# Four PSUM banks instead of two for the second attention's turns, and three kinds of VectorE work moved behind the next step's centring

## The chip, the cores and the metric

The kernel runs on one core of one Trainium2 chip. The metric is the device time of one execution in microseconds, lower is better. TensorE (PE) multiplies, VectorE (DVE), ScalarE (ACT) and GpSimd (POOL) do the elementwise work, and SyncE issues most transfers. The engines run side by side, each through its own list of instructions in order, and wait for one another with semaphores. TensorE writes into PSUM, which has 8 banks of 128 x 512 float32 here.

## The reference

Two layers, each with a cross attention and a feed-forward block, on 4 images of 512 tokens of width 512. The change lies in the second layer's attention and in the routing that follows it.

```python
x = x + _L0_xattn_ref(_layernorm(x), ctx, ...)
x = x + _L0_ffn_ref(_layernorm(x), ...)
x = x + _L1_xattn_ref(_layernorm(x), ctx, ...)
x = x + _L1_ffn_ref(_layernorm(x), ...)

def _L1_xattn_ref(q, latent_kv, Wq, Wkv_expand, Wout):
    qp = q @ Wq.T
    k, v = jnp.split(latent_kv @ Wkv_expand.T, 2, axis=-1)
    ...
    scores = jnp.einsum('bhqd,bhkd->bhqk', qh, kh) * inv_sqrt_d
    scores = jnp.where(causal, scores, jnp.finfo(scores.dtype).min)
    attn = jax.nn.softmax(scores, axis=-1)
    out = jnp.einsum('bhqk,bhkd->bhqd', attn, vh)
    ...
    return out @ Wout.T

def _L1_ffn_ref(x, w_router, w_gate, w_up, w_down, ...):
    logits = xf @ w_router.T
    top_vals, top_idx = jax.lax.top_k(logits, K)
    w_tok = jax.nn.softmax(top_vals.astype(jnp.float32), axis=-1)
    order = jnp.argsort(e_flat)
    ...
```

The last block sends each token to 4 of 64 experts; an expert takes up to 64 tokens, in the order of the tokens.

## The kernel before

Float32 products are made of three passes: each operand is split into a high part (a rounded copy, made by ScalarE, names ending in `_hi`) and a low part (what is left, a subtraction on VectorE, `_lo`), and `three_pass` (L114) multiplies high by high, low by high and high by low.

One hand-written list, `plan` (`main_plan`, L366), sets the order of the work. Each engine walks through the same list and issues what falls to it at each entry, so that moving an entry, or giving an engine's share an entry of its own, moves instructions on that engine. The second attention is 32 steps (4 images x 8 tiles, `step(t)`, L407), with the end of the feed-forward block (`ending`) and the routing of the image before (`routing`) laced in. An entry has a kind and an image b. For TensorE these are:

- `x`: four transposes of normalised input; `q`: 12 matmuls that make one of four query groups; `s`: scores; `p`: transposes of probabilities; `vv`: the value table (L1192); `o`: a value product; `y`: the output projection of one of four tiles.
- `rx`: transposes of a routed tile; `rl`: logits of two tiles (L1240); `rc`: the rank product, which counts earlier tokens of each expert (L1251); `rt`: the table product (L1264).

What `x`, `q`, `p`, `vv`, `o` and the four routing kinds compute goes into a "turn", one PSUM bank of the two in `tb`, taken in rotation. `own_bank` (L1082) lets TensorE wait until the turn two before has been read for the last time (`FREED`: for most kinds by VectorE's low part, for `rl` by the search for the indices, for `rt` by the addition to the tables). `bank(u)` (L760) gives the bank of an entry. The other banks are `sc` (2, scores) and `acc` (4, `y` of the four tiles; before the attention the sums of the feed-forward block, behind it the shared expert).

VectorE does at a step t: `center` of the scores of tile t+2 (L1661: row maximum, subtraction), the low part of p(t), `soft_sum` (L1672), the low parts of x, q and o, `res` (the residual, L1878) and `r_stats`. For routing it does at `rl` the choice (`choose`, L1680: the largest values, their indices, the one-hot mask `r_hot`), at `rc` the ranks (`rank`, L1715), at `r_w` the weights (`weigh`, `slot_columns`), at `rt` nothing and at `tab` the addition to the tables. GpSimd multiplies the probabilities by the reciprocal sums (L1025), adds the chosen masks up (L1032, L1037), on which `rc` waits, and makes the payload of the table (L1048, L1054), on which `rt` waits.

For one half image the chain is: `rl` on TensorE, choice on VectorE, mask on GpSimd, `rc` on TensorE, ranks and weights on VectorE, payload on GpSimd, `rt` on TensorE.

Behind the last image's routing, 64 experts run in 32 pairs; their weights are fetched ahead into 7 slots, and each slot is filled again once its expert is done.

```python
            def own_bank(u):
                n = TURNS[u]
                if n >= 2:
                    pe.wait_ge(*FREED[ORDER[n - 2]])
                return bank(u)
```

## Time and profile before

| | us |
|---|---|
| median of 3 runs | 1533.3 |
| lowest, highest | 1531.48, 1534.61 |
| the profiled execution | 1530.52 |
| its span, first to last instruction | 1528.7 |
| TensorE busy in the span | 1417.0 (93%) |
| VectorE busy | 678.5 (44%) |
| ScalarE busy | 395.9 (26%) |
| GpSimd busy | 406.1 (27%) |

The profile is that of one execution. The busy share is an average over stages of different kind: first the whole first layer, then the second attention, the end of routing and the experts. Busy times overlap, since the engines work side by side. A matmul's duration is modelled and longer than the distance to the next one.

### The profile page before, as it was taken

How to read it: one execution, taken by the hardware profiler on the slowest of the kernel's cores; microseconds unless marked ns; L12 is line 12 of the kernel's file. 1: busy time of each engine (PE TensorE's matmuls, PEld its weight loads, DVE VectorE, ACT ScalarE, POOL GpSimd, SP SyncE). 2: the span in 40 equal slices, each digit the busy share in tenths (PEclk: the TensorE clock that was granted, in tenths of full speed). 3: DMA queues.
4: the chain of work that ended last, by engine and by line, in shares of the span. 5: the costliest groups of instructions: out<-in, count | busy, mean ns of one | idle time of the engine just before them, and what ended most of it. 6: DMA issues, size and time to landing. Idle time of an engine off the chain costs nothing.

```text
span 1528.7 us, 18149 instructions
## 1 busy us (share of the span) xinstructions
PE 1417.0 (93%) x6912; PEld 1008.3 (66%) x6912; DVE 678.5 (44%) x1279; ACT 395.9 (26%) x703; POOL 406.1 (27%) x459
## 2 busy tenths in 40 slices
PE   6989999999999999999995888787999999999997
PEld 5668888888888888887773677676444444444444
DVE  3456776765435225225339777673311111111127
ACT  3323333334322212213323343331211111111110
POOL 1001111112215216216324343342222222222215
PEclk9999999998999999989998999998999999999999
DMA  8942222434221001001112231347399999999998
GB/s 253 354 138 66 84 79 79 129 111 121 73 82 55 1 28 56 1 28 42 56 49 98 101 111 56 131 148 290 132 362 397 396 392 397 398 397 398 397 396 312
DMA packets 113205, 274.90 MB, mean 180 GB/s; under 512 B 19552, under 2 KB 36960, under 8 KB 113120
## 3 DMA queue, kind: packets, MB, share of 16 engines
q1 hardware_dynamic: 92784, 232.05, 41.1%
q10 hardware_dynamic: 13456, 25.43, 4.4%
q0 software_dynamic: 6880, 16.26, 4.2%
q8 instruction: 56, 0.92, 0.2%
q14 instruction: 29, 0.24, 0.0%
HBM read 232.02 MB, written 41.68 MB: 179 GB/s over the span
## 4 chain that ended last, share of the span: by engine, by line
PE 75%; DVE 11%; issue 4%; ACT 2%; POOL 1%; DMA 1%; DVEq 0%; ACTq 0%; POOLq 0%
PE sc L1309 10%; PE tb L116 7%; PE tb L118 7%; PE tb L117 7%; PE acc L116 6%; PE acc L118 6%; PE acc L117 6%; PE acc L1333 5%; PE acc L1287 5%; PE sc L118 3%; PE sc L117 3%; PE sc L116 3%; PE acc L1283 2%; PE tb L1091 1%; DVE e_ht L1916 1%
## 5 line engine op out<-in xcount | busy, mean ns | idle before, releaser
L964 POOL TENSOR_TENSOR f_h_lo<-f_h,f_h_hi 128x512 fp32r<-128x512 f32 x64 | 82.7, 1292 | 310.1 <-ACT f_h_hi L1555 310.1
L1913 DVE TENSOR_TENSOR e_h<-e_sg,sc 128x384 f32<-128x384 f32 x32 | 17.7, 554 | 236.3 <-PE sc L1309 236.3
L1827 DVE TENSOR_TENSOR f_h<-f_relu 128x512 f32<-128x512 f32 x64 | 53.8, 841 | 140.9 <-ACT f_relu L1551 135.7
L116 PE MATMUL tb<-f_xt_hi,up_hi 128*128 128x512 f32 x256 | 104.9, 410 | 2.2 <-DVE a_kbd L1856 2.2
L118 PE MATMUL tb<-f_xt_lo,up_hi 128*128 128x512 f32 x256 | 103.4, 404 | 0.0
L117 PE MATMUL tb<-f_xt_hi,up_lo 128*128 128x512 f32 x256 | 103.2, 403 | 0.0
L116 PE MATMUL acc<-dn_hi,f_h_hi 128*128 128x512 f32 x256 | 100.0, 391 | 0.5 <-POOL f_h_lo L964 0.5
L111 POOL TENSOR_TENSOR e_carriers<-ident 1x1 f32<-1x1 f32 x62 | 23.3, 376 | 288.7 <-ACT e_y L1636 284.7
L118 PE MATMUL acc<-dn_lo,f_h_hi 128*128 128x512 f32 x256 | 99.7, 389 | 0.0
L117 PE MATMUL acc<-dn_hi,f_h_lo 128*128 128x512 f32 x256 | 99.6, 389 | 0.0
L1333 PE MATMUL acc<-e_wd,e_ht 128*64 128x512 f32 x384 | 89.4, 600 | 8.1 <-DVE e_ht L1916 8.1
L1309 PE MATMUL sc<-e_wg,e_xgt 128*64 128x384 f32 x512 | 88.3, 487 | 3.8 <-DMA e_wu<-in_L_ffn_w_up 2.9
L1555 ACT CAST f_h_hi<-f_h 128x512 fp32r<-128x512 f32 x64 | 39.8, 621 | 188.1 <-PE acc L118 133.1
L1309 PE MATMUL sc<-e_wu,e_xgt 128*64 128x384 f32 x512 | 88.1, 486 | 0.0
L996 POOL TENSOR_TENSOR z_probs<-z_probs,z_rc 128x512 f32<-128x512 f32 x32 | 34.4, 1076 | 179.9 <-DVE z_rc L1781 179.9
L1309 PEld LDWEIGHTS sc<-e_wg,e_xgt 128*64 128x64 f32 x512 | 37.2, 137 | 56.5 <-issue 52.2
L1551 ACT ACTIVATE f_relu<-tb 128x512 f32<-128x512 f32 x64 | 38.2, 597 | 130.2 <-PE tb L118 130.1
L1309 PEld LDWEIGHTS sc<-e_wu,e_xgt 128*64 128x64 f32 x512 | 37.7, 137 | 44.8 <-issue 40.7
L1636 ACT ACTIVATE e_y<-acc,e_sweight 128x512 f32<-128x512 f32 x30 | 20.6, 687 | 155.2 <-PE acc L1333 155.2
L1025 POOL TENSOR_TENSOR a_probs<-a_probs,a_rc 128x512 f32<-128x512 f32 x32 | 33.4, 1045 | 102.9 <-DVE a_rc L1678 102.9
L116 PEld LDWEIGHTS tb<-f_xt_hi,up_hi 128*128 128x128 f32 x256 | 50.7, 198 | 13.5 <-DVE a_kbd L1856 3.0
L1333 PEld LDWEIGHTS acc<-e_wd,e_ht 128*64 128x64 f32 x384 | 24.7, 136 | 50.8 <-issue 36.6
(277 smaller groups left out, 3362.0 us busy)
## 6 DMA issues: line engine op xcount, KB each, us to landing
e_wd<-in_L_ffn_w_down SPq DMA_DIRECT2D x64, 768.0 KB, 18.9
e_wg<-in_L_ffn_w_gate SPq DMA_DIRECT2D x64, 768.0 KB, 17.9
e_wu<-in_L_ffn_w_up SPq DMA_DIRECT2D x64, 768.0 KB, 20.3
v_d<-f_v ACTq DMA_DIRECT2D x16, 512.0 KB, 4.7
z_v_raw<-v_d SPq DMA_DIRECT2D x64, 128.0 KB, 2.7
o_part<-sums_d SPq DMA_DIRECT2D x16, 512.0 KB, 9.8
sums_d<-zero_row ACTq DMA_DIRECT2D x1, 4352.0 KB, 16.4
f_wq<-in_L_xattn_Wq SPq DMA_DIRECT2D x16, 256.0 KB, 4.7
```

The source lines that it names most:

```text
L116: pe.matmul(out, l_hi, r_hi, start=first, stop=False)
L117: pe.matmul(out, l_lo, r_hi, start=False, stop=False)
L118: return pe.matmul(out, l_hi, r_lo, start=False, stop=last)
L964: pool.tensor_tensor(h_lo[:, c % 2, :], h_f[:, :], h_hi[:, c % 2, :].bitcast(F32), ALU.subtract)\
L996: pool.tensor_tensor(pr, pr, rc0[:, n % 2, :].unsqueeze(2).to_broadcast([P, HH, L]), ALU.mult)\
L1025: pool.tensor_tensor(pr, pr, rc[:, n % 2, :].unsqueeze(2).to_broadcast([P, GH, L]), ALU.mult)\
L1287: mm = pe.matmul(out, ws[:, k, i * P:(i + 1) * P], rxt[b][:, k, :], start=(k == 0), stop=(k == KT - 1))
L1309: mm = pe.matmul(out[c, 0:EI], xgt[:, q % 2, k, c], weights[(2 * q + j) % NSLOT][:, k, :], start=(k == 0), stop=(k == KT - 1))
L1333: mm = pe.matmul(yb[c, :], ht[:, t, c], wd[(2 * q + j) % NSLOT][:, t, :], start=(t == 0), stop=(t == IT - 1))
L1551: act.activation(relu[:, :], bank(u), ACT.Relu).then_inc(t_act, 1)
L1555: act.copy(h_hi[:, c % 2, :], h_f[:, :]).then_inc(h_hi_done, 1)
L1827: dve.tensor_tensor(h_f[:, :], relu[:, :], relu[:, :], ALU.mult).then_inc(h_done, 1)
```

## The change

Three things change.

**Banks.** From the last feed-forward sum (`f_sum`) to the last projection (`y`) turns rotate through four banks, the two of `tb` and `acc` 2 and 3. `own_bank` waits for the last user of the same bank, now mostly the turn four before; the first user of `acc` 2 or 3 waits for all feed-forward sums. The projection keeps `acc` 0 and 1: tile st uses `acc` st % 2 and waits for the residual of tile st - 2. Behind the attention there are two banks again.

**Query low parts.** VectorE's share of `q` becomes an entry of its own, `ql`, in the next step behind its `s`, that is, behind the centring (except for the first two and the last query group of image 0 and the last of image 1, which stay where they were).

**Choice, ranking, weights.** VectorE's and GpSimd's share of `rl` becomes `pick`, and VectorE's share of `rc` becomes `rank`, each in the next step behind its centring (and behind `ql`). `r_w` moves one step on, to just ahead of `rt`. In the last two half images, behind the attention, the order of VectorE stays as it was. TensorE's order stays the same everywhere.

```diff
@@ def step(t)
-        n = t - M - 6
-        if n >= 0 and n % M < ST and n % HALF == 1:
-            out.append(("tab", n // M, n % M // HALF))
+        b, r = divmod(t - 1, M)
+        if 0 <= b < LAST and t != M:
+            out += [("ql", b + 1, i) for i, lag in enumerate((3, 4, 6, 7)) if r == lag]
+        out += [("ql", 0, 2)] if t == -1 else []
+        for lag, kind in ((6, "tab"), (5, "rank"), (4, "pick")):
+            n = t - M - lag
+            if n >= 0 and n % M < ST and n % HALF == 1:
+                out.append((kind, n // M, n % M // HALF))
...
@@ def routing(g)
-        for lag, kinds in ((1, ("r_stats",)), (5, ("rt",)), (4, ("r_exp", "rc", "r_w")), (3, ("rl",)), (2, ("rx",))):
+        for lag, kinds in ((1, ("r_stats",)), (5, ("r_w", "rt")), (4, ("r_exp", "rc")), (3, ("rl",)), (2, ("rx",))):
...
-        TURNS, FREED, HIGH = {}, {}, {}
+        TURNS, FREED, HIGH, BANK, LAST_USE, users = {}, {}, {}, {}, {}, {}
+        banks, wide = (tb[:, 0, :], tb[:, 1, :], acc[:, 2, :], acc[:, 3, :]), 2
...
             if u[0] in ACT_FREES + DVE_FREES + ("rl", "rt"):
+                n = sum(BANK[v] < wide for v in TURNS) if wide == 2 else len(TURNS)
+                BANK[u] = n % wide
+                LAST_USE[u] = users.get(BANK[u])
+                users[BANK[u]] = u
...
+            if u == ("f_sum", LAST, ST - 1):
+                wide = 4
+            if u == ("y", LAST, ST - 1):
+                wide = 2
...
             def own_bank(u):
-                n = TURNS[u]
-                if n >= 2:
-                    pe.wait_ge(*FREED[ORDER[n - 2]])
+                if LAST_USE[u] is not None:
+                    pe.wait_ge(*FREED[LAST_USE[u]])
+                elif BANK[u] >= 2:
+                    pe.wait_ge(sum_done, NB * ST)
                 return bank(u)
...
@@ def project(b, st)
-                if b == 0:
+                if b == 0 and st < 2:
                     pe.wait_ge(wq_lo_done, 2 * KT)
                     pe.wait_ge(sum_done, LAST * ST + st + 1)
                 else:
-                    pe.wait_ge(res_done, NT + (b - 1) * ST + st + 1)
+                    pe.wait_ge(res_done, NT + b * ST + st - 1)
...
@@ def shared(n)
+                elif n == 0:
+                    pe.wait_ge(res_done, NT + NT)
+                    pe.wait_ge(sh_ld, 48)
                 else:
-                    pe.wait_ge(res_done, NT + LAST * ST + 2 + n)
-                    pe.wait_ge(sh_ld, 48)
+                    pe.wait_ge(*FREED[users[n + 1]])
...
@@ VectorE
-                elif kind in SPLIT:
+                elif kind in SPLIT and kind != "q" or kind == "ql":
+                    u = ("q",) + u[1:] if kind == "ql" else u
...
-                elif kind == "rl":
-                    choose(u)
+                elif kind == "pick":
+                    choose(("rl",) + u[1:])
...
-                elif kind == "rc":
-                    rank(u)
+                elif kind == "rank":
+                    rank(("rc",) + u[1:])
```

On GpSimd the share of `rl` (the masks) likewise goes to `pick`.

The new order at three places. First TensorE at step 0, where the first turns fall into new banks; `a_p_done` counts the probabilities that GpSimd has finished, `a_xn` the normalised input, and `head_ld3` is the name printed for the counter of VectorE's last reads. Before:

```order
L1184 MATMUL tb<-ident,a_probs 128x128 [waits a_p_done,head_ld3]
L1184 MATMUL tb<-ident,a_probs 128x128 x3
L1091 MATMUL tb<-ident,a_xl 128x128 [waits head_ld3,a_xn]
L1091 MATMUL tb<-ident,a_xl 128x128 x3
L1192 MATMUL tb<-a_wkv,a_lat 64x512 [waits head_ld3]
L1192 MATMUL tb<-a_wkv,a_lat 64x512
```

After the change:

```order
L1201 MATMUL tb<-ident,a_probs 128x128 [waits a_p_done,head_ld3]
L1201 MATMUL tb<-ident,a_probs 128x128 x3
L1108 MATMUL acc<-ident,a_xl 128x128 [waits f_sum_done,a_xn]
L1108 MATMUL acc<-ident,a_xl 128x128 x3
L1209 MATMUL acc<-a_wkv,a_lat 64x512 [waits f_sum_done]
L1209 MATMUL acc<-a_wkv,a_lat 64x512
```

The order is the same; the transposes of x and the value table write to `acc` and wait for the feed-forward sums in place of a last read by VectorE.

Second VectorE around step 4, in image 0. Before:

```order
L1843 TENSOR_TENSOR f_y<-f_y,f_xr 128x512
L1664 TENSOR_REDUCE a_mx<-sc 128x8
L1668 TENSOR_TENSOR a_probs<-sc,a_mx 128x512
L1815 TENSOR_TENSOR a_ot_lo_931<-tb,a_ot_hi 128x512
L1815 TENSOR_TENSOR a_ot_lo_932<-tb,a_ot_hi 128x512
L1815 TENSOR_TENSOR a_pt_lo<-tb,a_pt_hi 128x4x128
L1674 TENSOR_REDUCE a_sm<-a_probs 128x8
L1678 RECIPROCAL a_rc<-a_sm 128x8
L1815 TENSOR_TENSOR a_q_lo<-tb,a_q_hi 128x512
L327 BN_STATS a_x_bn<-a_xl 128x6 x2
```

After the change:

```order
L1863 TENSOR_TENSOR f_y<-f_y,f_xr 128x512
L1683 TENSOR_REDUCE a_mx<-sc 128x8
L1687 TENSOR_TENSOR a_probs<-sc,a_mx 128x512
L1835 TENSOR_TENSOR a_q_lo<-acc,a_q_hi 128x512
L1835 TENSOR_TENSOR a_ot_lo_931<-tb,a_ot_hi 128x512
L1835 TENSOR_TENSOR a_ot_lo_932<-tb,a_ot_hi 128x512
L1835 TENSOR_TENSOR a_pt_lo<-acc,a_pt_hi 128x4x128
L1693 TENSOR_REDUCE a_sm<-a_probs 128x8
L1697 RECIPROCAL a_rc<-a_sm 128x8
L327 BN_STATS a_x_bn<-a_xl 128x6 x2
```

The low part of the query group (`a_q_lo`, of step 3) now stands behind the centring of step 4, and that of step 4 is gone from the end of its step; the low parts of two value products and of one turn of probabilities stay where they were.

Third VectorE at steps 12 and 13 of image 1's attention, where the first half of image 0 is routed. Before:

```order
L334 BN_AGGR r_x_mv<-r_x_bn 128x2
L1687 MAX r_top<-tb 128x8 x2
L1690 MAX_INDEX r_idx<-r_top,tb 128x8 x2
L1691 TENSOR_TENSOR r_e<-r_top 128x8
L1694 CAST r_idxf<-r_idx 128x8
L1701 TENSOR_TENSOR r_hot<-r_eid,r_idxf 128x512
L1664 TENSOR_REDUCE a_mx<-sc 128x8
L1668 TENSOR_TENSOR a_probs<-sc,a_mx 128x512
L1815 TENSOR_TENSOR a_pt_lo<-tb,a_pt_hi 128x4x128
L1674 TENSOR_REDUCE a_sm<-a_probs 128x8
L1678 RECIPROCAL a_rc<-a_sm 128x8
L327 BN_STATS a_x_bn<-a_xl 128x6 x2
```

After the change:

```order
L1683 TENSOR_REDUCE a_mx<-sc 128x8
L1687 TENSOR_TENSOR a_probs<-sc,a_mx 128x512
L1835 TENSOR_TENSOR a_q_lo<-acc,a_q_hi 128x512
L1706 MAX r_top<-acc 128x8 x2
L1709 MAX_INDEX r_idx<-r_top,acc 128x8 x2
L1710 TENSOR_TENSOR r_e<-r_top 128x8
L1713 CAST r_idxf<-r_idx 128x8
L1720 TENSOR_TENSOR r_hot<-r_eid,r_idxf 128x512
L1835 TENSOR_TENSOR a_pt_lo<-tb,a_pt_hi 128x4x128
L1693 TENSOR_REDUCE a_sm<-a_probs 128x8
L1697 RECIPROCAL a_rc<-a_sm 128x8
L327 BN_STATS a_x_bn<-a_xl 128x6 x2
```

The choice (`MAX` to `r_hot`) stood ahead of the centring (`a_mx`, `a_probs`); it now stands behind it and behind the low part of a query group.

## Rows read from the trace of the kernel before

**Rows 1.** Stages: from:to and length in us, busy PE, PEld, DVE, ACT, POOL, PEclk, DMA, GB/s.

```profile
805.67:865.43 59.76, 39.26 (x175) 28.03 (x175) 50.19 (x91) 21.02 (x39) 25.00 (x25) 0.86 0.34 122
865.43:890.10 24.67, 22.60 (x127) 19.01 (x127) 20.13 (x40) 10.45 (x18) 6.76 (x13) 1.00 0.29 95
890.10:954.60 64.50, 54.28 (x314) 45.17 (x313) 46.99 (x109) 24.35 (x42) 23.59 (x41) 0.95 0.19 64
954.60:1017.50 62.90, 54.26 (x305) 44.32 (x304) 43.63 (x99) 21.21 (x38) 22.68 (x39) 0.95 0.30 105
1017.50:1047.45 29.95, 20.56 (x109) 16.88 (x110) 16.46 (x47) 6.95 (x14) 11.96 (x18) 0.77 0.56 198
...
1099.50:1500.00 400.50, 389.44 (x1864) 173.37 (x1866) 66.50 (x109) 51.78 (x88) 89.89 (x121) 1.00 1.01 386
```

**Rows 2.** Waits of PE from 804 to 1048: who, for whom, total us, times, longest.

```profile
PE tb L1251 <- issue: 5.7, 3, 1.9
PE tb L1192 <- DVE a_pt_lo L1815: 4.9, 1, 4.9
PE tb L1184 <- DVE r_tabs L1742: 4.5, 2, 2.5
...
PE tb L1184 <- DVE r_idx L1690: 1.8, 2, 1.2
```

**Rows 3.** Waits of DVE from 809 to 868, same columns.

```profile
DVE a_q_lo L1815 <- ACT a_q_hi L1531: 4.4, 2, 2.3
...
DVE a_pt_lo L1815 <- ACT a_pt_hi L1531: 1.3, 1, 1.3
```

**Rows 4.** Timeline of DVE in image 0: start, us, instruction, idle time ahead in brackets.

```profile
823.48 1.00 DVE L362 TENSOR_SCALAR f_y<-f_y,f_y_mv,f_y_rs 128x512 f32<-128x512 f32 x2
...
829.14 2.95 DVE L362 TENSOR_SCALAR f_y<-f_y,f_y_mv,f_y_rs 128x512 f32<-128x512 f32 x2
...
846.40 0.69 DVE L1815 TENSOR_TENSOR a_q_lo<-tb,a_q_hi 128x512 fp32r<-128x512 f32 x1 [2.07 <-ACT a_q_hi L1531]
```

**Rows 5.** Timeline of PE, steps 8 to 17, same columns.

```profile
863.90 0.40 PE L116 MATMUL tb<-a_pt_hi,a_vb_hi 128*128 128x512 f32 x1
...
895.21 0.50 PE L116 MATMUL tb<-a_xt_hi,a_wq_hi 128*128 128x512 f32 x1 [0.65 <-DVE a_ot_lo L1815]
...
898.11 1.89 PE L1240 MATMUL tb<-r_wr,r_xt 128*128 128x64 f32 x16
...
904.93 0.19 PE L1251 MATMUL tb<-r_seen,r_ones 128*128 128x64 bf16 x1 [1.89 <-issue]
...
913.65 1.96 PE L1264 MATMUL tb<-r_payload,r_slothot 128*64 128x128 f32 x16
...
920.85 0.66 PE L1184 MATMUL tb<-ident,a_probs 128*128 128x128 f32 x4 [2.54 <-DVE r_tabs L1739]
...
938.54 1.26 PE L1091 MATMUL tb<-ident,a_xl 128*128 128x128 f32 x8 [1.26 <-DVE r_tabs L1742]
```

**Rows 6.** Timeline of DVE at the first choice.

```profile
901.61 0.32 DVE L1687 MAX8 r_top<-tb 128x8 f32<-128x64 f32 x2
...
902.57 0.69 DVE L1701 TENSOR_TENSOR r_hot<-r_eid,r_idxf 128x512 f32<-128x512 f32 x1
903.18 0.68 DVE L1664 TENSOR_REDUCE a_mx<-sc 128x8 f32<-128x512 f32 x1
...
904.50 0.68 DVE L1815 TENSOR_TENSOR a_pt_lo<-tb,a_pt_hi 128x512 fp32r<-128x512 f32 x1
```

**Rows 7.** Instruction groups of POOL, 804 to 1048: busy us, mean ns, idle before.

```profile
L1025 POOL TENSOR_TENSOR a_probs<-a_probs,a_rc 128x512 f32<-128x512 f32 x30 | 31.3, 1045 | 90.6 <-DVE a_rc L1678 90.6
...
L1032 POOL TENSOR_TENSOR r_mask<-r_hot 128x256 f32<-128x256 f32 x6 | 4.3, 723 | 17.9 <-DVE r_hot L1701 17.9
...
L1037 POOL TENSOR_TENSOR r_mask<-r_mask 128x128 bf16<-128x128 f32 x6 | 2.7, 454 | 0.5
```

**Rows 8.** One stretch, columns as in rows 1.

```profile
900.00:913.70 13.70, 9.80 (x48) 7.99 (x47) 12.68 (x37) 4.41 (x8) 8.80 (x16) 0.75 0.29 91
```

More of the change, by code:

```diff
@@ L433, in step @@
             out += [("q", b + 1, i) for i, lag in enumerate((3, 4, 6, 7)) if r == lag]
-        out += {-2: [("q", 0, 2), ("a_scale", 1, 1)], -1: [("q", 0, 3), ("a_scale", 1, 2), ("a_scale", 1, 3)]}.get(t, [])
+        out += {-2: [("q", 0, 2), ("a_scale", 1, 1)], -1: [("q", 0, 3), ("ql", 0, 3), ("a_scale", 1, 2), ("a_scale", 1, 3)],
+                M - 1: [("ql", 1, 3)]}.get(t, [])
         if b >= 1 and r < ST:
@@ L507, in main_plan @@
     plan += [("r_scale", LAST, 2), ("res", LAST, 3), ("r_stats", LAST, 3), ("rx", LAST, 2), ("rl", LAST, 0), ("unit", 0),
-             ("r_scale", LAST, 3), ("rx", LAST, 3), ("r_exp", LAST, 0), ("rc", LAST, 0), ("r_w", LAST, 0), ("unit", 1),
-             ("rl", LAST, 1), ("rt", LAST, 0), ("tab", LAST, 0), ("unit", 2), ("r_exp", LAST, 1), ("rc", LAST, 1),
-             ("r_w", LAST, 1), ("unit", 3), ("rt", LAST, 1), ("tab", LAST, 1), ("slots",), ("unit", 4), ("unit", 5), ("xg", 0)]
+             ("r_scale", LAST, 3), ("pick", LAST, 0), ("rx", LAST, 3), ("r_exp", LAST, 0), ("rc", LAST, 0),
+             ("rank", LAST, 0), ("r_w", LAST, 0), ("unit", 1), ("rl", LAST, 1), ("pick", LAST, 1), ("rt", LAST, 0),
+             ("tab", LAST, 0), ("unit", 2), ("r_exp", LAST, 1), ("rc", LAST, 1),
+             ("rank", LAST, 1), ("r_w", LAST, 1), ("unit", 3), ("rt", LAST, 1), ("tab", LAST, 1), ("slots",), ("unit", 4), ("unit", 5), ("xg", 0)]
     unit = 6
@@ L760, in bank @@
         def bank(u):
-            return tb[:, TURNS[u] % 2, :]
+            return banks[BANK[u]]
         block = ctx.enter_context(nc.Block())
@@ L1885, in _ @@
                         dve.memset(seen[:, 0, :], 0.0).then_inc(seen_done, 1)
-                elif kind == "rl":
-                    choose(u)
+                elif kind == "pick":
+                    choose(("rl",) + u[1:])
                 elif kind == "r_w":
```

6 lines of the change are left out of this document (2 added, 4 removed), and 2 rows, old and new, of the table between.

## The prediction

> **What bounds the kernel now.** I read the stages first [rows 1]. In the expert stage the DMA queues are full (1.01 of 16 engines from 1099.50 us on) and TensorE is busy 389 of 400 us; it starts once the routing of the last image has ended, so what is won before it is kept and nothing is won in it. The second attention, 805.67 to 1047.45 us, is the loose part: over its five stages TensorE is busy 191 of 242 us, VectorE 177. In image 0 (805.67 to 865.43) VectorE is the fuller one, 50.2 of 59.8 us; it carries the end of the feed-forward block as well. In images 1 and 2 TensorE is busy 54.3 of 64.5 and of 62.9 us.
>
> Then the waits of TensorE in the attention [rows 2]. Most name a low part on VectorE that the waiting matmul does not read. The value product waits 4.9 us for a_pt_lo because its result has to go into the bank that a_pt_lo still reads; turns of probabilities wait 4.5 us for r_tabs and 1.8 us for r_idx in the same way. These are waits for one of two banks. Waits for data are fewer; the largest is that of the rank product (L1251, 5.7 us), which stands before the mask from GpSimd. So the change has two sides: it removes the bank waits, and it moves the chain behind the data waits.
>
> **Part 1, image 0, steps 0 to 7.** From the first centring behind the feed-forward sums to step 8, VectorE waits for ScalarE by three kinds of wait, 4.4, 2.3 and 1.3 us, 8.0 us together (the first and the last in [rows 3]). Each is a wait for a high part whose matmul had stood before a bank. VectorE's work there is unchanged. I followed the stage in order. The first turn into a new bank must wait for the last f_sum; that costs nothing, since VectorE itself comes to that turn only behind f_sum, statistics and a centring. From there TensorE is ahead of VectorE, which runs through to the low part of the second query group of image 1, at 846.0 us by my count. Before it was at 846.4 [rows 4], behind 4.7 us of idle time, but ahead of five instructions that now precede it. Scores, turns, the last two query groups and a value table follow on TensorE without a wait, 9.6 us of matmuls, so that the value products of step 8 start at 855.6, where they started at 863.90 [rows 5]. **Gain 8.3 us.** Bounds: 3 us, if the order brings VectorE waits for scores as it has them in image 1, and 9.6, all its idle time in the stage [rows 1].
>
> VectorE takes 2.95 us for two scalings of f_y at 829 us, 1.00 us for the same two at 823 [rows 4]; GpSimd multiplies by gamma beside the slow ones. The Trainium skill, page "SBUF — State Buffer", section "Who interferes with whom", says that some VectorE instructions and GpSimd's lock each other out of a shared port for a whole instruction. By it a shifted order can make one such meeting more or less, 2 us either way.
>
> **Part 2, steps 8 to 11** (865.43 to 890.10). TensorE is idle 2.1 us here [rows 1], and 1.2 us of it is one bank wait before a turn of x. The projection's first matmul still stands before the low part of o. Only two accumulators are left for the projection: tile 2 now needs the residual of tile 0, issued on VectorE a step earlier. Cost nothing, hidden by the scores, turns and the projection of tile 1 between them; without that cover at most 0.7 us, one pass of VectorE. **Gain 1.5 us**, bounds 0 and 2.1.
>
> **Part 3, images 1 and 2, steps 12 to 19.** TensorE's non-work in the 64.5 us of image 1 is 10.2 us idle and 0.05 x 54.3 = 2.7 us of slow clock [rows 1]. Here routing sets the pace, one chain for each half image: logits (rl), choice and mask, rank product (rc), ranks, weights and payload, table (rt), then the next rl. I compare it link by link. Durations [rows 5 to 7]: centring 1.3 (903.18 to 904.50), a low part 0.7, choice 1.6 (901.61 to 903.26), mask 0.7 + 0.5 with the gap 1.3; ranking is taken like the centring, two passes, 1.3; turn and scores together 1.1.
> - rl to rc, first half: before 4.9 us (logits end 900.0, rc 904.93). Now the choice stands behind the next centring and a query low part: turn and scores 1.1, centring 1.3, low part 0.7, choice 1.6, mask 1.3 = 6.0. **1.1 us longer.** TensorE has 1.5 us to do meanwhile and stands before rc for 4.5 us in one piece, where it now waits 1.2 (bank, r_idx) and 1.9 us (mask).
> - rc to rt, first half: before 8.7 us, part of it at a slow clock [rows 8], so that the payload was not waited for. Now turn and scores 1.3, centring 1.3, ranking 1.3, low part 0.8, sum 0.8, weights 0.5; GpSimd then does the probabilities (1.0) ahead of the payload (1.1): 8.1 us. **0.5 us shorter**, rounded.
> - rl to rc, second half: before 6.6 us, 2.5 of it a wait for the bank of the table (turn at 920.85). Now 6.0: **0.6 shorter.** Its rc to rt stands as it was, within 0.2.
> - Outside the chain two bank waits go: 0.65 before the second query group (895.21) and 1.26 before the turns at 938.54.
>
> Sum per image: -1.1 + 0.5 + 0.6 + 0.2 + 0.65 + 1.26 = **2.1, taken as 2.0 us**, twice: 4.0. The remaining bank waits turn into waits for data in the chain. Bounds per image: -9.4 (for each half centring 1.3 and low part 0.7 in front of the choice, low part and sum 1.6 in front of the weights, probabilities 1.0 in front of the payload: 4.6, rounded up, with nothing saved) and +7.3, its 10.2 us of idle time less some 2.9 before rc and r_n.
>
> **Part 4, image 3 and the end.** There is no query group here. From 1017.50 to 1047.45 two turns of probabilities wait 0.6 us (r_idx) and 2.0 us (r_tabs) for a bank; the tables behind them move with the chain. **Gain 2.5 us**, bounds -2 and 6. The last two choices and all behind them keep their order and their two banks; the first shared unit now asks for all 16 residuals, the last of which runs ahead of two routed tiles and their logits. Cost nothing; without that cover 0.7 us.
>
> **Sum:** 8.3 + 1.5 + 4.0 + 2.5 = 16.3 us. The profiled execution took 1530.5 us, so 1514.2; the median of the three runs, 1533.3, stands 2.8 us above it: **1517.0 us.**
>
> **The rivals.**
> *Slower: the routing chain pays and the banks do not.* The place is rl to rt in six half images (the last two keep their order). Each link that moved back costs its full price, 4.7 us a half, 28 us, because TensorE reaches rl no earlier relative to VectorE. Against it stand 9.8 us of parts 1 and 2 and some 10 us of bank waits for r_idx and r_tabs [rows 2] that went: 8 us slower, 1541. It decides from 3.3 us lost per half image on. For it: rc already waits 1.9 us three times. Against it: VectorE is busy 47.0 of 64.5 us in image 1 [rows 1], and the slack is what the moved low parts are to free for this chain.
> *Clock.* From 900.0 to 913.7 us, behind two waits close together, the granted clock is 0.75: 1.2 GHz half of the time, and 0.25 x 9.8 = 2.5 us of TensorE's work lost [rows 8]. Images 1 and 2 have one such stretch each (0.95 in rows 1). If the waits of 4.5 us before rc bring one in every half, two more cost 5 us, and nothing of part 3 remains: 1517 + 4 + 5 = 1526. The Trainium skill, page "TensorE: Matmul & The Clock Gate", section "A second HAM failure mode: psum-queue depth-cycling", tells of a kernel that cycled through banks, idled briefly between groups and had its clock swing; by that rule this case is the likely one. The trace speaks half against it: in steps 8 to 11 with their 2.1 us of scattered idle time the clock stays at 1.00 [rows 1].
> *More.* TensorE runs so far ahead that the chain starts earlier too, and the 7.3 us of images 1 and 2 come back, with most of the slow clock of image 3 (0.77): 8.3 + 1.5 + 14.6 + 6 = 30, 1503.
> *Nothing:* the turns stand before their data, not their bank, so that four banks do no more than two; within 3 us. The value product that waits for a_pt_lo without reading it [rows 2] speaks against it.
>
> **How the numbers follow.** Forecast, gain 12 to 22: 0.52. More, 22 to 30: 0.13. Clock and other losses, gain 4 to 12: 0.20. Nothing: 0.06. Slower: 0.09. Below 0.2% (3 us) a measurement of this kernel could not tell a difference. So faster 0.85, within 0.06, slower 0.09. The range 1506 to 1527 takes in gains of 27 down to 6: most of "more" and of "clock", and the bounds of part 1. Left out are slower, nothing and the ends of the two, some 0.2.
>
> **What would show it.** Right: the wait of 4.9 us before the value product is gone, and the value products of step 8 start some 8 us earlier with VectorE over 90% busy until then; in images 1 and 2 TensorE's waits name the mask (rank product) and the payload, with one piece of about 4.5 us in each, and the period is near 62.5 us; the expert stage is as long as before and starts 16 us earlier. Wrong: image 0 keeps its VectorE waits; or the period of image 1 grows over 64.5 us (the slower rival); or the stages of images 1 and 2 show a clock under 0.95; or the expert stage takes the gain back.

## The result, and the profile after

The changed kernel took 1527.27 us (median of seven runs, 1526.26 to 1531.35), the kernel before 1531.9 us beside it. The ratio is 0.9972, 95% interval 0.9960 to 0.9983: faster by 0.28%, some 4 us, where 16.3 were forecast, and just outside the range (1506 to 1527). The profiled execution took 1527.27 us with a span of 1525.5, 3.2 us less than the one before.

To see where the time went, both traces are cut at the same marks: the end of the last f_sum on VectorE (808.04 us before, 809.64 after), the first logits of images 0, 1, 2 and 3 on TensorE, and the first expert matmul. Images are routed one image late, so the second stage, which starts with the logits of image 0, is called image 1 here as in the prediction, and so on. First the stages of before (from:to and length, busy PE, PEld, DVE, ACT, POOL, granted clock, DMA share, GB/s):

```profile
808.04:898.11 90.07, 68.49 (x331) 52.30 (x332) 72.77 (x135) 35.05 (x63) 33.80 (x42) 0.91 0.32 111
898.11:962.42 64.31, 54.09 (x311) 45.02 (x310) 46.99 (x109) 24.35 (x42) 23.48 (x40) 0.95 0.19 62
962.42:1017.52 55.10, 47.19 (x271) 38.82 (x269) 38.81 (x91) 17.65 (x32) 20.75 (x35) 0.94 0.32 115
1017.52:1063.40 45.88, 32.72 (x172) 27.23 (x173) 23.16 (x64) 10.44 (x19) 16.65 (x34) 0.84 0.72 269
1063.40:1099.50 36.10, 32.96 (x132) 19.42 (x130) 13.37 (x50) 10.49 (x13) 11.60 (x16) 0.92 0.50 198
```

and the same five stages of the changed kernel:

```profile
809.64:888.96 79.32, 66.25 (x335) 52.48 (x336) 71.22 (x135) 34.55 (x63) 33.58 (x42) 0.91 0.36 126
888.96:952.93 63.97, 52.53 (x312) 44.79 (x311) 47.52 (x110) 24.12 (x42) 23.05 (x41) 0.95 0.18 62
952.93:1011.62 58.69, 45.72 (x271) 38.82 (x270) 39.52 (x91) 16.83 (x30) 21.22 (x36) 0.94 0.31 107
1011.62:1058.83 47.21, 31.21 (x175) 26.12 (x173) 23.88 (x65) 11.27 (x20) 16.33 (x34) 0.86 0.69 258
1058.83:1095.47 36.64, 33.50 (x132) 19.28 (x130) 13.36 (x50) 10.49 (x13) 11.60 (x16) 0.91 0.50 201
```

From the last f_sum to the first expert matmul it was 291.5 us and is 285.8: **5.7 us won**. The first stage (image 0 and what follows up to the first logits) gives 10.8. Then the sign turns: image 1 still gives 0.3, but image 2 takes 3.6, image 3 takes 1.3 and the ending 0.5. Of the 5.7 us the profiled execution shows 3.2, because it reached the last f_sum 1.6 us later, in code that the change does not touch, and spent 0.8 us more behind 1095.47. The granted clock is the same in every stage to 0.02: what was lost behind image 0 is not clock that was there before.

The three waits for a bank in [rows 2] are gone from TensorE: for r_tabs, for r_idx, and for a_pt_lo before L1192, which is the value table (the prediction calls it the value product). Shorter ones are left, among them three of 1.7 us before a query group, whose bank a moved low part (a_q_lo) has yet to read. In their place, from 804 to 1048 us (who, for whom, total us, times, longest):

```profile
PE tb L1268 <- DVE a_pt_lo L1835: 9.0, 2, 4.7
PE acc L1268 <- DVE a_pt_lo L1835: 7.4, 2, 4.7
PE acc L1281 <- POOL r_payload L1070: 7.4, 3, 3.5
PE tb L1281 <- POOL r_payload L1070: 4.9, 2, 3.8
```

L1268 is the rank product (rc), which now stands up to 4.7 us at a time before the mask (a_pt_lo, the row's releaser, is the instruction behind the choice; the mask ends at 897.07). L1281 is the table (rt), 12.3 us in five waits for the payload; before it was 1.6 in one. VectorE's waits in the same stretch, first before, then after:

```profile
DVE a_mx L1664 <- PE sc L118: 11.6, 5, 3.6
```

```profile
DVE a_mx L1683 <- PE sc L118: 30.7, 12, 7.2
```

The centring (a_mx) waited 11.6 us for scores and now waits 30.7. Not all of that is new idle time: VectorE's waits for logits (10.6 us) and for high parts of queries (14.4) fell to 1.6 and 0.7, because the choice and the queries' low parts now stand behind the centring, and all its waits in this stretch add up to 56 us in both kernels. So VectorE waits no less than before, and TensorE's waits for banks have become waits for data from VectorE and GpSimd. One turn of it, in image 1, on TensorE (start, us, instruction, idle time ahead in brackets):

```profile
857.93 0.39 PE L116 MATMUL acc<-a_pt_hi,a_vb_hi 128*128 128x512 f32 x1
...
888.96 1.89 PE L1257 MATMUL acc<-r_wr,r_xt 128*128 128x64 f32 x16
...
897.18 0.21 PE L1268 MATMUL acc<-r_seen,r_ones 128*128 128x64 bf16 x1 [4.66 <-DVE a_pt_lo L1835]
...
898.16 0.56 PE L116 MATMUL sc<-a_kbd,a_q_hi 128*128 128x256 f32 x1
...
907.28 1.93 PE L1281 MATMUL acc<-r_payload,r_slothot 128*64 128x128 f32 x16 [2.74 <-POOL r_payload L1070]
```

on VectorE:

```profile
845.53 0.68 DVE L1835 TENSOR_TENSOR a_q_lo<-acc,a_q_hi 128x512 fp32r<-128x512 f32 x1
...
900.31 0.69 DVE L1683 TENSOR_REDUCE a_mx<-sc 128x8 f32<-128x512 f32 x1 [1.17 <-PE sc L1193]
...
901.64 0.68 DVE L1737 TENSOR_TENSOR r_ranked<-r_hot,acc 128x512 f32<-128x512 f32 x1
...
904.73 0.89 DVE L1731 TENSOR_TENSOR r_w<-r_e,r_erc 128x8 f32<-128x8 f32 x1
...
905.54 0.68 DVE L1747 TENSOR_TENSOR r_slothot<-r_eid,r_rankk 128x512 f32<-128x512 f32 x1
...
911.95 0.69 DVE L1683 TENSOR_REDUCE a_mx<-sc 128x8 f32<-128x512 f32 x1 [5.73 <-PE sc L118]
```

and on GpSimd:

```profile
904.55 1.04 POOL L1041 TENSOR_TENSOR a_probs<-a_probs,a_rc 128x512 f32<-128x512 f32 x1 [2.82 <-DVE a_rc L1697]
...
905.70 1.44 POOL L1070 TENSOR_TENSOR r_payload<-r_hot,r_w 128x512 f32<-128x512 f32 x1
```

The rank product starts at 897.18, 8.2 us behind the start of the logits (before 6.8, [rows 5]). The scores of the next step stand behind it (898.16), at 1.2 GHz (the granted clock is 0.50 from 897 to 900 us; 0.60 from 896 to 904, row below in run 4), so that the centring starts only at 900.31, 3.1 us behind the rank product. Ranking, low part, sum and weights follow, then GpSimd's payload (905.70, 1.44 us) behind its probabilities; the table starts at 907.28, 10.1 us behind the rank product (before 8.7). Now VectorE has nothing to do: the next scores stand on TensorE behind the table and the second logits, and it idles 5.73 us until 911.95.

### The profile page after: what moved, and what is told of

It reads as the page before. It is cut to its first block, busy times and chain, and to the rows that moved or that the text cites. A ratio compares the mean times of both kernels' runs of the same rounds, so it can differ in the third digit from the quotient of the medians.

```text
span 1525.5 us, 18145 instructions
## 1 busy us (share of the span) xinstructions
PE 1412.5 (93%) x6912; PEld 1010.0 (66%) x6912; DVE 678.4 (44%) x1279; ACT 395.3 (26%) x703; POOL 406.1 (27%) x459
## 4 chain that ended last, share of the span: by engine, by line
PE 70%; DVE 10%; SPq 4%; issue 4%; DMA 3%; ACT 2%; POOL 2%; DVEq 0%; ACTq 0%; POOLq 0%
PE sc L1328 7%; PE acc L116 7%; PE tb L116 7%; PE acc L118 7%; PE acc L117 7%; PE tb L118 6%; PE tb L117 6%; PE acc L1306 4%; PE acc L1352 4%; PE sc L118 3%; PE sc L117 3%; PE sc L116 3%; SPq L806 2%; PE acc L1302 2%; DMA e_wu<-in_L_ffn_w_up 2%
## 5 line engine op out<-in xcount | busy, mean ns | idle before, releaser
L1933 DVE TENSOR_TENSOR e_h<-e_sg,sc 128x384 f32<-128x384 f32 x32 | 17.7, 554 | 237.1 <-PE sc L1328 237.1
```

## The experiments

Each run is compared with the kernel before on the same chip. "Stretch" is the time from the last f_sum to the first expert matmul in the run's profiled execution: 291.5 us before, 285.8 in the changed kernel. It leaves out the scatter of what stands ahead and behind, but holds some of its own: image 0 alone took between 77.7 and 79.3 us in runs whose order up to there is the same, and the executions of one kernel spread by 2 to 9 us. So two stretches that differ by 2 or 3 us are not told apart by them alone; the ratios, each with its interval, stand beside them.

**1. Four banks alone (e1_banks).** The plan of before in the changed kernel; banks, projection and everything else as changed.

```diff
-                elif kind in SPLIT and kind != "q" or kind == "ql":
-                    u = ("q",) + u[1:] if kind == "ql" else u
+                elif kind in SPLIT:
...
-                elif kind == "pick":
-                    choose(("rl",) + u[1:])
+                elif kind == "rl":
+                    choose(u)
...
-                elif kind == "rank":
-                    rank(("rc",) + u[1:])
+                elif kind == "rc":
+                    rank(u)
```

> Four banks alone; queries' low parts, choice, ranking and weights stand where they stood before. Theory (the banks give, the moved routing chain takes): the value products of step 8 start 7 to 9 us earlier as in the changed kernel, the first logits reach the rank product in 5 to 6.8 us (before 4.9 to 6.8, changed 8.2), and images 1 to 3 lose nothing: 9 to 14 us faster than before, 1518 to 1523. Rival 1 (the loss in images 1 to 3 belongs to the banks, through the two accumulators left to the projection): as the changed kernel or worse, 1526 to 1529. Rival 2 (the gain in image 0 belongs to the moved low parts of the queries, not to the banks): 1530 to 1532, and VectorE still waits 4 us for the high part of a query in image 0.

Measured: 1512.22 us, ratio 0.9879 (0.9863 to 0.9896), stretch 273.8: **12 us less than with the moved order**, and more than the theory gave. Its stages:

```profile
808.58:888.10 79.52, 65.14 (x334) 52.46 (x335) 72.17 (x134) 34.33 (x63) 33.30 (x42) 0.94 0.37 126
888.10:946.70 58.60, 52.70 (x312) 45.12 (x311) 46.52 (x110) 24.14 (x42) 23.52 (x41) 0.94 0.19 68
946.70:997.70 51.00, 45.77 (x271) 38.92 (x270) 38.25 (x91) 16.86 (x30) 21.59 (x36) 0.93 0.35 123
997.70:1045.90 48.20, 34.70 (x175) 29.22 (x174) 23.77 (x65) 11.26 (x20) 16.68 (x34) 0.78 0.69 257
```

Image 0 takes 79.5 us, as in the changed kernel (79.3), so its gain belongs to the banks, and rival 2 falls; images 1 and 2 take 58.6 and 51.0 us (before 64.3 and 55.1, changed 64.0 and 58.7), so rival 1 falls: the accumulators cost nothing that shows. The same turn in image 1, on TensorE, VectorE and GpSimd:

```profile
894.93 0.19 PE L1261 MATMUL acc<-r_seen,r_ones 128*128 128x64 bf16 x1 [3.27 <-issue]
...
903.68 1.96 PE L1274 MATMUL acc<-r_payload,r_slothot 128*64 128x128 f32 x16
```

```profile
892.56 0.69 DVE L1713 TENSOR_TENSOR r_hot<-r_eid,r_idxf 128x512 f32<-128x512 f32 x1
...
899.49 0.18 DVE L1724 TENSOR_TENSOR r_w<-r_e,r_erc 128x8 f32<-128x8 f32 x1
...
900.20 0.68 DVE L1676 TENSOR_REDUCE a_mx<-sc 128x8 f32<-128x512 f32 x1
```

```profile
900.34 1.06 POOL L1063 TENSOR_TENSOR r_payload<-r_hot,r_w 128x512 f32<-128x512 f32 x1
```

The choice (one-hot at 892.56) comes ahead of a centring, the weights (899.49) ahead of the next one, the payload is ready at 901.40 and the table starts right behind the query group, without a wait. The clock of images 1 to 3 is no better than in the changed kernel (0.94, 0.93, 0.78 against 0.95, 0.94, 0.86): the scores behind the rank product run at 1.2 GHz here too, but neither choice, ranking nor weights stand behind them. Image 3 is the exception: it took 48.2 us, 2.3 more than before and 1.0 more than in the changed kernel, at a clock of 0.78. Its loss is therefore not that of the moved order.

**2. The routing order back, low parts moved (e3_route_back).**

```diff
-        for lag, kind in ((6, "tab"), (5, "rank"), (4, "pick")):
+        for lag, kind in ((6, "tab"),):
...
-            out += [("ql", b + 1, i) for i, lag in enumerate((3, 4, 6, 7)) if r == lag]
+            out += [("ql", b + 1, i) for i, lag in enumerate((3, 4, 6)) if r == lag]
...
-(5, ("r_w", "rt")), (4, ("r_exp", "rc")), (3, ("rl",)),
+(5, ("rt",)), (4, ("r_exp", "rc", "rank", "r_w")), (3, ("rl", "pick")),
```

> The changed kernel with choice, mask, ranking and weights (and the last query group's low part of each image) back in their old places; four banks and the other three low parts moved. Theory (the moved routing chain costs about 2 us in each of images 1 and 2 and 1 in image 3, where 2 to 2.5 were to be won): the wait before the rank product falls from 4.7 to 2 to 3 us, and the kernel takes 1517 to 1522, 5 to 10 less than the changed one. Rival 1 (the loss is in the moved low parts or the two accumulators): 1526 to 1529, no better than the changed kernel.

Measured: 1516.59 us, ratio 0.9907 (0.9890 to 0.9924), stretch 272.8. From run 1 it can't be told apart (the stretch is 1.0 us shorter, the ratio higher, and the intervals meet), so the low parts that stay moved neither give nor take much; choice, ranking and weights together take all of the 12 to 13 us.

**3. The rank product behind the next scores (e6_rc_later).** The idle time before it filled with work that is needed.

```diff
-(4, ("r_exp", "rc"))
+(4, ("r_exp",))
...
-                out.append((kind, n // M, n % M // HALF))
+                out += [(k, n // M, n % M // HALF) for k in (("rc", "rank") if kind == "rank" else (kind,))]
```

> The changed kernel with the rank product issued behind the scores of the next step instead of ahead of them; nothing else moves. Theory: TensorE's wait before the rank product holds up scores that do not need it; they move into the wait, which falls from 4.7 to about 3 us in the first half of each image, and the centring behind them starts 1.5 to 3 us earlier: 1.5 to 2 us for each of three images, 1521 to 1523 against 1527 of the changed kernel. Rival 2 (only the drop of the clock behind the wait costs): a wait of 3 us is left and the clock still falls behind it: under 2 us, 1525 to 1527. Rival 3 (the chain rl to rt sets the pace whatever stands beside it): no gain, 1527.

Measured: 1525.28 us, ratio 0.9968 (0.9955 to 0.9980), stretch 286.0: the time of the changed kernel, as rival 3 has it, but not for its reason. In the first half of image 1 the wait moved to the table:

```profile
902.95 3.65 PE L1281 MATMUL acc<-r_payload,r_slothot 128*64 128x128 f32 x16 [5.28 <-POOL r_payload L1070]
```

The wait before the rank product fell from 4.66 to 0.47 us and that before the table grew from 2.74 to 5.28. The way from logits to table still became shorter in first halves (17.1 us instead of 18.3 in image 1, 15.1 instead of 18.2 in image 2). But behind the 5.28 us the granted clock was 0.50 from 904 to 912 us, and from the next logits to their rank product it took 12.9 us instead of 8.1. So image 1 took 68.3 us (changed 64.0) and image 2 55.2 (58.7): the equal time is a loss and a gain that cancel.

**4. Constants in that wait (e7_fill).** TensorE kept busy, nothing else moved.

```diff
+                if n < 2 * LAST and n % 2 == 0:
+                    for _ in range(24):
+                        pe.matmul(out[:, 0:HG * L], ident_b[:, :], causal[:, :], start=True, stop=True)
                 pe.wait_ge(mask_done, n + 1)
```

> The changed kernel with 24 matmuls of 256 columns of constants ahead of the wait for the mask, into the bank that the rank product then overwrites, in the first half of images 0 to 2: some 2.6 us of work at full clock inside a wait of 4.3 to 4.7 us. Rival 2 (the clock alone): the granted clock no longer falls to 0.5 behind the wait, scores and turns take half their time there, and 2 us for each of three images come back: 1520 to 1522. Theory (wait, order and clock together): the clock stays up, but the wait and the payload behind the probabilities remain: 0.5 to 1.2 us for each, 1523 to 1526.

Measured: 1528.46 us, ratio 0.9984 (0.9973 to 0.9996), stretch 284.2; both expectations missed. Two stretches of it, columns as in the stages above:

```profile
896.00:904.00 8.00, 5.56 (x38) 4.31 (x36) 7.76 (x20) 3.81 (x6) 5.88 (x12) 0.99 0.20 65
904.00:912.00 8.00, 6.46 (x30) 6.16 (x30) 0.48 (x1) 0.00 (x0) 1.39 (x1) 0.50 0.01 2
```

Against them the same two of the changed kernel:

```profile
896.00:904.00 8.00, 6.82 (x32) 6.07 (x33) 6.70 (x16) 1.81 (x3) 5.25 (x10) 0.60 0.27 88
904.00:912.00 8.00, 5.26 (x44) 4.70 (x43) 2.17 (x7) 2.00 (x3) 2.48 (x2) 1.00 0.01 2
```

And the rank product, the centring behind it and the table, first on TensorE, then on VectorE:

```profile
896.68 0.20 PE L1271 MATMUL acc<-r_seen,r_ones 128*128 128x64 bf16 x1 [0.16 <-POOL r_mask L1053]
...
905.54 3.64 PE L1284 MATMUL acc<-r_payload,r_slothot 128*64 128x128 f32 x16 [3.82 <-POOL r_payload L1070]
```

```profile
898.61 0.65 DVE L1686 TENSOR_REDUCE a_mx<-sc 128x8 f32<-128x512 f32 x1
```

The clock behind the rank product rose from 0.60 to 0.99. The centring now starts 1.9 us behind the rank product instead of 3.1, and the table 8.9 us behind it instead of 10.1. Then the clock fell behind the next wait, 3.82 us for the payload, to 0.50 (0.55 from 912 to 922 us), where table, logits and scores, with VectorE idle, all stand in the chain: image 1 took 68.5 us. In image 2 the clock stayed at 1.00, although a wait of 3.80 us for the payload stands there too, and the stage took 56.1 us instead of 58.7. Why it fell behind the one wait and not behind the other is not shown. The clock is worth something, but filling one of two waits moved its fall to the other in image 1.

**5 and 6. One part back at a time (e4_pick_back, e5_rank_back).** Run 5 puts only the choice and mask back, run 6 only ranking and weights (with the last low part).

```diff
# run 5
-(3, ("rl",))
+(3, ("rl", "pick"))
# run 6
-(5, ("r_w", "rt")), (4, ("r_exp", "rc"))
+(5, ("rt",)), (4, ("r_exp", "rc", "rank", "r_w"))
```

> The changed kernel with choice and mask alone back behind the logits, ahead of the next centring; ranking and weights stay moved. By the links of the run with the order of before (logits to rank product 2.3 to 2.6 us shorter in each half of images 1 and 2 than in the changed kernel): theory A (of the 12 to 13 us that the moved order costs behind the last feed-forward sum, the larger part is the moved choice) 7 to 10 us less than the changed kernel, 1517 to 1520. Theory B (the larger part is the moved ranking and weights, which end the chain behind the sum and the probabilities): 2 to 5 us less, 1522 to 1525.

> The changed kernel with ranking and weights (and the last query group's low part of each image) back behind the rank product; choice and mask stay moved. Theory A (the choice costs most): 2 to 5 us less than the changed kernel, 1522 to 1525; the rank product still waits over 4 us in first halves. Theory B: 7 to 10 less, 1517 to 1520, with the table's wait for the payload (3 to 4 us) gone. If the two are not additive (each by itself leaves TensorE a wait that the other then fills), both of these runs gain less than 4 us.

Measured: choice back 1522.11 us, ratio 0.9931 (0.9906 to 0.9956), stretch 283.7; ranking and weights back 1516.92 us, ratio 0.9891 (0.9871 to 0.9911), stretch 277.3. Ranking and weights carry the larger part by both measures, as theory B has it. How much is left for the choice the two measures do not agree on. By the stretches, of 13.0 us 8.5 come back with ranking and weights, 2.1 with the choice alone, 4.5 with the choice once the others are back. By the ratios ranking and weights alone give back 12 us, as much as everything together in run 2 (10), and the choice alone 6; once the others are back its place shows nothing. The executions of run 5 lie between 1517.45 and 1526.53 us, and both profiles are of slower ones (1524.92 and 1519.02), so the 2.1 and the 4.5 are not to be relied on.

**7. Weights alone (e10_weights).** Ranking stays behind the centring; the weights come right behind the ranking.

```diff
-(5, ("r_w", "rt"))
+(5, ("rt",))
...
-                out.append((kind, n // M, n % M // HALF))
+                out += [(k, n // M, n % M // HALF) for k in (("rank", "r_w") if kind == "rank" else (kind,))]
```

> The changed kernel with the weights (and the payload behind them on GpSimd) right behind the ranking, ahead of the low part of the probabilities and the sum; choice, ranking and rank product stay where the change put them. Ranking and weights together gave back 8.5 us when both were put back, the choice 2.1 (from the last feed-forward sum to the first expert matmul of the profiled executions). Theory C (the step that costs is the weights' place: behind the sum, and on GpSimd behind the probabilities, so that TensorE stands before the table): 5 to 8 us less than the changed kernel, 1519 to 1522, and the waits for the payload fall from 12.3 to under 6 us. Theory D (the ranking behind the centring costs as much, because its centring needs scores that stand behind the rank product): 1 to 3 us less, 1524 to 1526.

Measured: 1521.79 us, ratio 0.9932 (0.9917 to 0.9947), stretch 280.6, 5.2 less than the changed kernel; the waits for the payload from 804 to 1065 us fell from 12.3 to 4.8 us in all. Theory C. The step from here to run 6, 3.3 us in the stretch, is the ranking (with the last low part).

**8 and 9. Two more orders (e8_rc_rw, e9_best).** Run 8 joins runs 3 and 7; run 9 also has the choice back.

```diff
# run 8
-(5, ("r_w", "rt")), (4, ("r_exp", "rc"))
+(5, ("rt",)), (4, ("r_exp",))
...
+                out += [(k, n // M, n % M // HALF) for k in (("rc", "rank", "r_w") if kind == "rank" else (kind,))]
# run 9, in addition
-(3, ("rl",))
+(3, ("rl", "pick"))
```

> The run with the rank product behind the next scores, and in addition the weights (with the payload on GpSimd) right behind the ranking, ahead of the low part of the probabilities and of the sum; the choice stays moved. There the wait had only gone on from the rank product to the table (5.3 us for the payload). Theory: the payload then starts some 2.5 us earlier in each first half, ahead of the probabilities: 6 to 9 us less than the changed kernel, 1518 to 1521. Rival (the wait goes on again, to the logits' next link or to VectorE's sum): within 2 us of the run without it, 1523 to 1526.

> The run before this one in the list, with the choice back behind the logits too: of the moved order only the queries' low parts and the ranking behind the next centring are left, the weights right behind the ranking, the rank product behind the next scores. If a scores' matmul inside the wait for the mask is worth what is left of that wait (3.2 and 2.1 us in the run with four banks alone): 1507 to 1511, 2 to 5 us under the four banks alone (1512). If that wait costs nothing there, because VectorE sets the pace: 1511 to 1515. If the ranking behind the centring costs as much as the moved choice: 1516 to 1520.

Measured: 1516.98 us, ratio 0.9903 (0.9881 to 0.9926), stretch 275.7, and 1518.34 us, ratio 0.9914 (0.9893 to 0.9934), stretch 276.8. With the weights early, the rank product behind the scores does give 4.9 us over run 7, where in run 3 it gave nothing in sum: there the wait had gone on to the payload. With all of this the choice's place does not show, and neither run is better than the old order.

**10. The old order, scores ahead of the rank product (e11_scores).** Run 1 with "rc" on TensorE moved behind the next scores; VectorE keeps its order.

```diff
             out.append(("s", *divmod(t + 2, M)))
+        n = t - M - 5
+        if n >= 0 and n % M < ST and n % HALF == 1:
+            out.append(("rc", n // M, n % M // HALF))
...
-(4, ("r_exp", "rc", "r_w"))
+(4, ("r_exp", "rank", "r_w"))
```

> The kernel with four banks and the old order, and the rank product issued on TensorE behind the scores of the next step; VectorE and GpSimd keep their order. There 2.1 to 3.3 us of waits before the rank product were left in each half. If TensorE sets the pace of that stretch: 1 to 1.5 us for each of four halves, 1507 to 1510. If the chain on VectorE and GpSimd sets it (the scores are not needed sooner, since the centring stands behind the weights): 1511 to 1514, as without it.

Measured: 1513.56 us, ratio 0.9885 (0.9867 to 0.9903), stretch 273.0: as run 1. There the chain sets the pace, not the scores.

**11. The routing order alone, two banks (e12_order).** The kernel before with choice, ranking and weights moved; the queries' low parts stay.

```diff
+        for lag, kind in ((6, "tab"), (5, "rank"), (4, "pick")):
...
-(5, ("rt",)), (4, ("r_exp", "rc", "r_w")), (3, ("rl",)),
+(5, ("r_w", "rt")), (4, ("r_exp", "rc")), (3, ("rl",)),
```

> The kernel before, two banks, with choice, mask, ranking and weights moved as in the change; the queries' low parts stay in their place (with two banks the turn after the logits would wait for a low part that stands behind scores issued later). Theory (the moved routing costs by itself 12 us, whatever the banks): 8 to 13 us slower than before, 1540 to 1545. Rival (on two banks the same idle time is spent before banks anyway): within 3 us of before, 1530 to 1535. A third way (the order had to go with two banks because each bank is held until the choice and the ranking have read it, so that the next turn now waits longer for its bank): over 15 us slower.

Measured: 1553.48 us, ratio 1.0128 (1.0109 to 1.0148): slower by 1.3%, some 20 us, stretch 313.6 (22.1 more). The third way. TensorE's waits from 804 to 1065 us:

```profile
PE tb L1267 <- POOL r_payload L1057: 12.3, 5, 3.5
PE tb L1187 <- DVE r_idx L1693: 6.8, 3, 2.5
...
PE tb L1187 <- DVE r_ranked L1721: 4.2, 2, 2.1
```

To the waits for the payload (12.3 us, as in the changed kernel) come banks held until the moved choice and ranking have read them: 6.8 us for r_idx (1.8 before, [rows 2]) and 4.2 for r_ranked, which is not among the waits before. The four variants give a square (on four banks the moved order includes the queries' low parts, which by run 2 cost little): in the stretch the moved order costs 12.0 us on four banks and 22.1 on two; the banks give 17.7 with the old order and 27.8 with the moved one.

**12. Four banks, old order, the waits filled (e13_banks_fill).**

```diff
+                if n in (0, 2, 4, 5):
+                    for _ in range(16):
+                        pe.matmul(out[:, 0:HG * L], ident_b[:, :], causal[:, :], start=True, stop=True)
                 pe.wait_ge(mask_done, n + 1)
```

> The kernel with four banks and the old order, with 16 matmuls of constants ahead of the wait for the mask, into the bank that the rank product then overwrites, in the four halves where that wait is 2.1 to 3.3 us. Behind these waits the granted clock there was 0.61 (896 to 904 us), 0.79 (952 to 960) and 0.50 (1008 to 1024). If the clock behind these waits is what is left to win: 3 to 5 us less than the four banks alone, 1507 to 1509. If it only falls behind the next wait instead, as in the run with such matmuls in the changed kernel (there 904 to 922 us went to 0.50 to 0.55 when 896 to 904 had been lifted to 0.99): 1511 to 1515.

Measured: 1510.36 us, ratio 0.9852 (0.9838 to 0.9865), stretch 267.5, the lowest of all. The three places in run 1:

```profile
896.00:904.00 8.00, 7.91 (x31) 6.63 (x32) 6.92 (x19) 2.07 (x5) 5.41 (x8) 0.61 0.28 98
952.00:960.00 8.00, 6.84 (x35) 5.84 (x36) 6.60 (x14) 3.39 (x7) 4.78 (x7) 0.79 0.70 259
1008.00:1024.00 16.00, 12.11 (x51) 10.50 (x51) 6.24 (x21) 1.87 (x4) 5.66 (x7) 0.50 0.40 148
```

and here:

```profile
896.00:904.00 8.00, 6.95 (x46) 5.90 (x46) 7.66 (x21) 3.60 (x8) 5.41 (x8) 1.00 0.32 100
952.00:960.00 8.00, 8.00 (x59) 6.96 (x57) 5.47 (x12) 2.39 (x4) 3.64 (x4) 1.00 0.58 201
1008.00:1024.00 16.00, 14.49 (x74) 12.14 (x73) 6.13 (x19) 1.86 (x4) 4.23 (x6) 0.77 0.40 139
```

The clock rose from 0.61, 0.79 and 0.50 to 1.00, 1.00 and 0.77, and images 1 to 3 took 56.3, 49.6 and 46.2 us where run 1 took 58.6, 51.0 and 48.2. By the profiled executions that is 6 us, by the ratios 0.27% or 4 us, and the intervals of the two runs still touch (0.9863 and 0.9865), so this last gain is likely and not settled. Nor is the clock settled as its cause: in run 2 image 1 ran at a clock of 1.00 as well and took 58.3 us. Work is added here, none left out: the rank product overwrites what the constants wrote.

## Why the prediction was wrong

The stretch won 5.7 us where 16.3 were forecast. Parts 1 and 2 gave 1.0 us more than forecast; part 3 fell short by 7.3 (3.3 lost instead of 4.0 won) and part 4 by 4.4.

**Part 1 held for its reason, and its sum in part by luck.** VectorE did run through: it was busy 35.29 of the 36.36 us from the last f_sum to 846.0. The second low part starts at 845.53 (846.0 forecast); counted from the last f_sum, which came 1.6 us later, that is 2.1 us sooner than forecast. From there to the value products of step 8 it took 12.4 us instead of 9.6: 0.7 us is the low part itself, and behind a wait of 2.08 us TensorE's granted clock was 0.85 from 846.21 to 857.93 us. The two misses nearly cancel. The value products start at 857.93 (855.6 forecast; 856.3 without the later entry), 7.6 us gained against 8.3. With part 2 it is 10.8 us against 9.8. Run 1 shows that the banks did it; the five instructions moved in VectorE's order did nothing that shows.

**Part 3 failed, at "rc to rt, first half".** The forecast had 8.1 us, of which "turn and scores 1.3"; the trace has 10.1, of which 3.1 for turn and scores (897.18 to 900.31). That term was mis-sized, and run 4 says by what: with the granted clock at 0.99 in that place it is 1.9 us and the link 8.9. So 1.2 us of the miss is the clock behind the 4.66 us wait, and 0.6 us is work that the term had too small at full clock. The other terms together came out nearly as forecast (6.8 worked, 7.0 measured): weights 1.15 instead of 0.5 and payload 1.44 instead of 1.1, less where weights and probabilities overlap. I had seen that a wait of 4.5 us would stand right ahead, and put the price of the clock behind it into a rival as lost work of TensorE, not into the chain, where it makes the centring late and with it ranking, weights and payload. "Rl to rc" was close, 1.4 us longer where 1.1 was forecast; both links of the second half came within 0.3, and what is left of the stage gave 2.6 us, where 1.9 were forecast outside the chain. Image 1 came out at 0.3 instead of 2.0: -1.4 - 1.4 + 0.5 + 0.0 + 2.6.

**"Twice" failed as well.** The links of image 1 were taken for image 2. But before the change the first half of image 2 ran logits to rank product in 5.6 us and on to the table in 7.6, where image 1 needed 6.8 and 8.7:

```profile
962.42 1.89 PE L1240 MATMUL tb<-r_wr,r_xt 128*128 128x64 f32 x16
...
968.06 0.19 PE L1251 MATMUL tb<-r_seen,r_ones 128*128 128x64 bf16 x1 [1.89 <-issue]
...
975.63 1.96 PE L1264 MATMUL tb<-r_payload,r_slothot 128*64 128x128 f32 x16
```

The moved links take 8.2 and 10.0 to 10.1 us in both images, so the first half of image 2 lost 5.0 us, and the stage 3.6 where 2.0 were to be won.

**Part 4 failed too, and its cause stays open.** Image 3 and the ending lost 1.9 us instead of winning 2.5, with the table waiting 3.48 us for the payload. But the moved order does not explain it: image 3 took 47.2 us in the changed kernel, 48.2 in run 1 with the old order on four banks, and 48.8 in run 11 with the moved order on two. Over all runs it lies between 45.9 and 49.7 us, and the two shortest, 45.9 in run 4 and 46.2 in run 12, are the two with the highest granted clock (0.91 and 0.87, against 0.78 to 0.86 in the others); before it was 45.9 at 0.84.

**The rivals.** The clock rival has the time (1526) but not the cause: the clock of the stages did not fall, and run 1 is 12 us faster in the stretch at a clock no better in images 1 to 3. What the clock does cost lies inside the link of part 3, some 1.2 us in the first halves of images 1 and 2 (run 4). The Trainium skill's rule on bank cycling, page "TensorE: Matmul & The Clock Gate", section "A second HAM failure mode: psum-queue depth-cycling", was weighed there: four banks instead of two made no stage's clock lower by more than 0.01 in the changed kernel (in run 1 image 3 fell from 0.84 to 0.78), so little here speaks for its price. The slower rival had the mechanism: the routing chain pays for each link moved back. It was priced at 4.7 us a half, 28 in all; the runs show 2.0 a half on four banks, 12.0 in all (13.1 in the four halves of images 1 and 2, nothing in image 3), under the 3.3 from which it would have decided. It stood against 17.7 us of the banks, where parts 1 and 2 and the bank waits had been put at 19.8. So a gain as large as the forecast is there, it belongs to the banks alone, and two thirds of it went back into the routing chain. That its size is near the forecast is luck in part: run 1 won 10.6, 5.7 and 4.1 us in images 0 to 2 and lost 2.7 in image 3 and the ending, where 9.8, 2.0, 2.0 and a gain of 2.5 had been put.

**What stays open.** How the loss divides between choice and ranking is not settled (runs 5 and 6), nor what sets the length of image 3; the ordering of all low parts with two banks was not tried, since a turn of routed rows would wait for a low part that stands behind scores issued later.

## What to carry to other kernels

When a change has two sides, such as more buffers and another order, cost each side by itself against the same base: here the buffers alone were worth 1.2% and the order took back 0.9. Before moving a step behind another on one in-order engine, follow who waits for it, and then what stands behind that waiter on its own queue: choice waits for scores, rank product for choice, next scores for rank product, and each engine idles while the other works. A wait that is only filled moves on to the next link, unless that link is ready by then.

## What the hardware showed

TensorE's queue is what closed the circle: the scores at 898.16 us needed nothing of the rank product, but came behind it. The Trainium skill, page "PSUM — Partial Sum Buffer", section "Engine vs sequencer instructions", says that matmuls start and complete in program order; the trace agrees.

The multiplication of the weights (128x8) took 0.89 us at 904.73, while GpSimd multiplied the probabilities (904.55 to 905.59), and 0.18 us at 899.49 in run 1, where GpSimd did a small step of a variance (0.20 us at 899.46). In the kernel before and in run 1 it took 0.17 or 0.18 us in all four turns of images 1 and 2. The payload took 1.44 us when it started beside the slot columns on VectorE (905.54), as in five of its six turns before the change, and 1.06 at 900.34 in run 1, just behind the slot columns (899.59, 0.68 us). The Trainium skill, page "SBUF — State Buffer", section "Who interferes with whom", says that a VectorE instruction with two inputs in SBUF contends with a GpSimd instruction that reads SBUF; both pairs agree. In this turn only the payload's 0.4 us lengthens the chain from ranking to table: the slow multiplication ends at 905.62, when GpSimd has only just finished the probabilities (905.59), behind which the payload stands.

The granted clock fell to 0.50, which is 1.2 GHz, behind a wait of 4.66 us in the changed kernel (897 to 900 us). Work put into that wait lifted it there, but in run 4 it fell behind the next wait (0.50 from 904 to 912). In run 12, with the old order, it stayed at 1.00 from 896 to 912 us.
